# Hybrid attention block on 8 cores: key projection ahead of values, three value banks, joined turns, head folds on GpSimd

## The chip, the cores and the metric

The kernel runs on the 8 cores of one Trainium2 chip, each core with its own slice of the rows and no exchange between cores. The metric is the device time of the slowest core, in microseconds (us). TensorE is written PE, VectorE DVE, ScalarE ACT, GpSimd POOL, and the engine that issues most DMAs SP, as the profile writes them.

## The reference

An input x of 2048 rows by 128 columns goes through four residual steps. Cut to what matters:

```python
x = x + attn_a(layernorm(x))   # attention over all 2048 rows, 16 heads of 8 columns, rotary q and k
x = x + ffn(layernorm(x))      # xr, xk mix a row with the row before it; sigmoid(xr Wr) * (relu(xk Wk)^2 Wv)
x = x + attn_b(layernorm(x))   # per row, attention of its 16 heads over one another (scores 16 x 16)
x = x + ffn(layernorm(x))
```

In attn_a, `softmax(q k^T / sqrt(8)) v` is taken per head over all 2048 keys and projected by Wp. In attn_b the scores are `einsum('bshd,bsgd->bshg', q, k)`, one 16 x 16 table for each row, so there are no keys of other rows.

## The kernel before, in words

Each core owns 256 rows (two tiles of 128) and needs keys and values of all 2048. So the first stage, about 34 us long, is done by every core for all rows, in four chunks of 512: load x, layer norm, turn it on PE (`turn_chunk`), copy it to `xnT` (ACT `copy_turned`), project keys (`keys(c)`, two matmuls of 512 columns, L1206 and L1207), rotate them (DVE `rope_k`, `k_add`, L827 to L835), and project values (`values(c)`, four matmuls into PSUM bank 6, L1224, copied by ACT `copy_v`, L572). All four chunks of values share bank 6, so `values(c)` waits until `copy_v(c-1)` is done.

The scores of attn_a are made in bf16 with three-part splits. Keys in f32 are split into high, mid and low parts by ACT (`k_high_part`, `k_mid_part`, L578 and L585) and by POOL (`k_rest_part`, `k_low_part`, L460 and L464), with chunk 2 done on DVE (`k2_rest_part`, `k2_low_part`). The parts are then stacked into `kst`, 48 rows for each head and half of the keys, beside 2 rows of ones: for heads 0 and 1 by PE through a selection matrix (`gather_q`, L1235, and `gather_k(h, n)`, L1250, copied by ACT `fill_q` and `fill_k`, L605), for heads 2 to 15 by DMAs (`stack_k`, L378), half of which SP issues and half POOL, once all low parts are there.

The attention itself follows the list `ORDER`, which `pe_order` writes out and which PE, ACT, and in their own loops DVE and POOL follow. It has 64 items `max` (four for each head): PE makes scores of 128 queries by 1024 keys (`max_scores`, L1362) in banks 4 and 5 or 6 and 7, DVE takes their maximum (L950), and POOL splits it into two bf16 parts (`split_max`). `fold` puts the maximum under the queries (`qmx`, ACT L682), `score` makes the transposed scores (L1398) in a ring of three banks (0, 1, 2), ACT takes the exponential (L691), and `pv` multiplies by values (`product_v`, L1415), two heads (a pair) into one bank as four strips of 32 partitions, two strips for each head, half of the keys each. At the end of a pair ACT copies the sums to `acc_sb` (L699), PE turns them (`turn_output`, L1424: two transposes), ACT copies the four strips of 9 columns to `o_strips` (L706), POOL adds strips two by two (`add_strips`, L493), DVE inverts the denominators (`recip_pair`, L963) and POOL divides (`divide`). Items named `halo` do the two rows before the core's own rows.

In the loop over `ORDER` item 0 of `max` waits for the queries and keys of head 0, and item 1 waits for `copy_v(3)`, since items 1, 3, 5 write bank 6. `gather_k` and `values(3)` are placed among the first items. Between real work `busy(n, ...)` (L1170) issues matmuls of 128 x 128 by 512 on a tile of zeros: 4 ahead of each of three gathers (`WARM_GATHER`), 3 ahead of each of items 0 to 6 and 2 ahead of items 7 to 10 (`WARM_MAX`). ACT loads the table of the exponential in `preload(1, ACT.Exp)` (L559) between `k_mid_part(3)` and `copy_v(3)`.

After the attention come the row steps of 256 rows: `mix(0)`, attn_b and `mix(1)`. In attn_b DVE multiplies queries and keys of all head pairs (`qk_products`, L1075 and L1076), folds 8 slices to 6 (L1079), PE sums the slices by matmuls with the identity (L1575), DVE takes maxima and subtracts (`below_max`), ACT takes the exponential, DVE multiplies by values (`v_first`, `v_rest`, L1091 and L1094), folds 16 slices to 12 (L1097), PE sums them (L1584), DVE sums the exponentials (`head_sums`, L1101) and divides (`divide_ctx`), and PE turns the result (`turn_rows`, L1470). The same is done for the one row before the own ones on 16 partitions (`t_query`, `t_scores`, `t_output` on DVE, three products on POOL, L545 to L551).

## Time and profile before

| what | us |
|---|---|
| median of 2 runs (188.97 to 190.19) | 189.58 |
| the profiled execution, its own time | 189.25 |
| its span, first to last instruction of the slowest core (core 0) | 187.4 |
| spans of the eight cores | 182.6 to 187.4 |
| PE busy on core 0 | 166.5 |
| DVE busy | 128.4 |
| ACT busy | 117.8 |
| POOL busy | 60.8 |

The profiled execution's time is 1.85 us longer than its longest span; that lies around the span. Busy times are of the whole span. They average three stages with different limits: up to about 50 us the attention is being prepared, from there to about 144 us it runs through the 16 heads, and the rest is the row steps. An engine's idle time matters only where it is the one that is waited for.

### The profile page before, as it was taken

How to read it: one execution, taken by the hardware profiler on the slowest of the kernel's cores; microseconds unless marked ns; L12 is line 12 of the kernel's file. 1: busy time of each engine (PE TensorE's matmuls, PEld its weight loads, DVE VectorE, ACT ScalarE, POOL GpSimd, SP SyncE). 2: the span in 40 equal slices, each digit the busy share in tenths (PEclk: the TensorE clock that was granted, in tenths of full speed). 3: DMA queues.
4: the chain of work that ended last, by engine and by line, in shares of the span. 5: the costliest groups of instructions: out<-in, count | busy, mean ns of one | idle time of the engine just before them, and what ended most of it. 6: DMA issues, size and time to landing. Idle time of an engine off the chain costs nothing.

```text
span 187.4 us, 3684 instructions; the slowest of 8 cores (182.6 to 187.4 us)
## 1 busy us (share of the span) xinstructions
PE 166.5 (89%) x1364; PEld 73.2 (39%) x1367; DVE 128.4 (68%) x238; ACT 117.8 (63%) x244; POOL 60.8 (32%) x129
## 2 busy tenths in 40 slices
PE   7998797789987999999999999999888898987883
PEld 2355453112123333343433333333233383576542
DVE  3799572255294998979799897997501446999642
ACT  3674637110179998989989899898983844314151
POOL 8858504700440444323754445220110002010000
PEclk9999999555699999999999999999999999999999
DMA  5960132443534422012221122000000000000000
GB/s 121 248 191 16 31 101 61 40 58 45 67 53 63 67 35 21 8 20 21 25 19 15 11 21 25 2 5 0 3 0 3 0 0 0 0 0 3 0 0 28
DMA packets 5016, 6.69 MB, mean 36 GB/s; under 512 B 1914, under 2 KB 3084, under 8 KB 4996
## 3 DMA queue, kind: packets, MB, share of 16 engines
q1 hardware_dynamic: 3432, 5.09, 12.6%
q0 software_dynamic: 1568, 1.38, 7.1%
q8 instruction: 11, 0.18, 0.4%
q14 instruction: 5, 0.04, 0.1%
HBM read 3.38 MB, written 0.33 MB: 20 GB/s over the span
## 4 chain that ended last, share of the span: by engine, by line
PE 66%; ACT 17%; DVE 11%; issue 4%; DVEq 0%
PE psum L1415 16%; PE psum L1362 10%; PE psum L1398 10%; PE psum L1170 9%; ACT probs L691 6%; ACT L559 3%; PE psum L1250 2%; ACT probs L613 2%; PE psum L1380 2%; PE psum L1424 2%; PE psum L1224 2%; PE psum L1206 1%; PE psum L1207 1%; DVE probs L1075 1%; DVE probs L1091 1%
## 5 line engine op out<-in xcount | busy, mean ns | idle before, releaser
L950 DVE TENSOR_REDUCE mpart<-psum 128x1 f32<-128x1024 f32 x64 | 76.1, 1219 | 22.2 <-PE psum L1362 22.0
L691 ACT ACTIVATE probs<-psum 128x512 f32<-128x512 f32 x128 | 69.6, 596 | 8.0 <-PE psum L1398 5.5
L1415 PE MATMUL psum<-probs,v 128*32 128x256 f32 x512 | 40.0, 390 | 0.0
L1398 PE MATMUL psum<-qmx,kst 50*128 50x256 bf16 x256 | 25.0, 270 | 2.7 <-ACT probs L691 1.2
L1362 PE MATMUL psum<-kst,qst 50*128 50x512 bf16 x128 | 26.0, 404 | 0.0
L378 POOL DMA_DIRECT2D kst<-k_parts x42 | 24.4, 590 | 1.0 <-POOL k_parts L464 0.8
L1170 PE MATMUL psum<-acc_sb 128*128 128x512 bf16 x52 | 19.7, 508 | 4.9 <-ACT v L572 2.6
L484 POOL CAST nmax_p<-nmax 128x4 bf16<-128x4 f32 x16 | 3.2, 202 | 58.9 <-DVE nmax L957 58.9
L1362 PEld LDWEIGHTS psum<-kst,qst 50*128 50x128 bf16 x128 | 6.2, 93 | 28.7 <-issue 27.4
L1415 PEld LDWEIGHTS psum<-probs,v 128*32 128x32 f32 x512 | 10.8, 108 | 12.4 <-issue 11.1
L1398 PEld LDWEIGHTS psum<-qmx,kst 50*128 50x128 bf16 x256 | 9.4, 93 | 13.0 <-ACT probs L691 7.6
L605 ACT ACTIVATE kst<-psum,cols 114x512 bf16<-114x512 f32 x4 | 2.7, 687 | 15.4 <-PE psum L1250 15.4
L1170 PEld LDWEIGHTS psum<-acc_sb 128*128 128x128 bf16 x55 | 5.1, 114 | 15.8 <-issue 9.6
L559 ACT ACT_TABLE_LOAD x8 | 10.3, 1283 | 0.9 <-PEq L1707 0.7
L682 ACT CAST qmx<-psum 114x256 bf16<-114x256 f32 x16 | 6.0, 373 | 6.1 <-PE psum L1383 5.6
L1481 PE MATMUL psum<-kst 114*128 114x512 bf16 x36 | 9.5, 380 | 0.2
L1584 PE MATMUL psum<-probs,const 128*128 128x128 f32 x48 | 6.4, 284 | 2.2 <-DVE probs L1097 1.7
L963 DVE RECIPROCAL o_rden<-o_sum 128x4 f32<-128x4 f32 x7 | 1.2, 177 | 8.6 <-POOL o_sum L493 8.6
L1584 PEld LDWEIGHTS psum<-probs,const 128*128 128x128 f32 x48 | 5.7, 191 | 3.1 <-DVE probs L1097 2.0
L537 POOL TENSOR_TENSOR xa<-xa,w_late 128x256 f32<-128x256 f32 x1 | 0.7, 726 | 18.4 <-DVE xnh L1012 18.4
L1575 PE MATMUL psum<-probs,const 128*128 128x256 f32 x24 | 5.7, 388 | 0.8 <-DVE probs L1075 0.8
L1224 PE MATMUL psum<-w_early,xnT 128*128 128x128 f32 x32 | 4.5, 284 | 1.7 <-ACT v L572 1.7
(205 smaller groups left out, 217.5 us busy)
## 6 DMA issues: line engine op xcount, KB each, us to landing
x<-in_x SPq DMA_DIRECT2D x4, 256.0 KB, 4.8
w_late<-in_w_late SPq DMA_DIRECT2D x1, 832.0 KB, 6.0
kst<-k_parts SPq DMA_DIRECT2D x14, 48.0 KB
kst<-k_parts POOLq DMA_DIRECT2D x14, 48.0 KB, 2.6
kst<-k_parts SPq DMA_DIRECT2D x14, 32.0 KB
kst<-k_parts POOLq DMA_DIRECT2D x14, 32.0 KB, 2.7
qst<-q_scratch SPq DMA_DIRECT2D x2, 168.0 KB
qst<-q_scratch SPq DMA_DIRECT2D x2, 112.0 KB
```

What stands on the lines that cost most here:

```text
L378: queue.dma_start(kst[a + first:a + first + n * HD, h, :], k_parts[h * HD:(h + 1) * HD, part, half].rearrange("r n t -> r (n t)").unsqueez ...
L559: act.activation(warm[:, n:n + 1], eps[:], func)
L682: act.copy(qmx[0:ALL_ROWS, h % 2, :], psum[0:ALL_ROWS, n % SLOTS, 0:OWN]).then_inc(ring_taken, 1)
L691: act.activation(probs[:, (h // 2) % 2, h % 2, KT_ITEM * g:KT_ITEM * (g + 1), :].rearrange("p t n -> p (t n)"), bank(n % SLOTS), ACT.Exp, ...
L950: dve.tensor_reduce(mpart[:, h % 2, qt, n:n + 1], max_banks(i), AX_X, ALU.max).then_inc(max_taken, 1)
L1170: pe.matmul(to, warm_rows[:, 0:to.shape[0]], warm_rows[:], start=True, stop=True)
L1224: last = pe.matmul(bank(V_BANK)[:, i * P:(i + 1) * P], xnT[:, at:at + P], w_early[:, WV, :], start=True, stop=True)
L1362: last = pe.matmul(max_banks(i)[:, half * CHUNK:(half + 1) * CHUNK], qst[a:b, h, qt * P:(qt + 1) * P], kst[a:b, h, n * CHUNK:(n + 1) * CHU ...
L1398: last = pe.matmul(bank((first + half) % SLOTS)[:, k * OWN:(k + 1) * OWN], kst[a:b, h, t * P:(t + 1) * P], qmx[a:b, h % 2, :], start=True, ...
L1415: last = pe.matmul(acc_strips(pair)[STRIP * s:STRIP * (s + 1), :], v32[:, t, 2 * pair + e, :], probs[:, pair % 2, e, t, :], start=(it == 0 ...
L1481: pe.matmul(bank(7), kst[0:ALL_ROWS, 1, 0:P], kst[0:ALL_ROWS, 1, 0:CHUNK], start=True, stop=True)
L1584: last = pe.matmul(bank(4 if t == 0 else 3, 0, P), ident, prod[:, 2 + t, g * P:(g + 1) * P], start=(g == 0), stop=(g == HV_SLICES - 1))
```

## The change

Four groups of edits:

- The first stage. `keys(3)` is issued ahead of `values(1)`. Values go to banks 6, 2, 3, 2, and `values(1)`, `values(2)`, `values(3)` move between the first items of `max`, as do the gathers. Item 1 waits for the first value copy only (and for the halo's query, which moves to bank 6). The `busy` matmuls around the gathers go, and of those ahead of items 0 to 10 two each stay at items 3, 5, 7 and 9. ACT loads the exponential's table after `deviation(3)`, and its splits and copies take another order. Chunk 2 of the keys is split by POOL like the others, so the two DVE operations go.
- The turn of a pair. The two transposes become two ordinary f32 matmuls of `acc_sb` with a constant `join` of 18 columns that adds the strips of a head while they are turned. ACT copies 36 columns straight to `o_sum`; `o_strips` and the addition on POOL (for the last pair on DVE) go. `recip_pair` waits for ACT's copy.
- attn_b. `fold_qk` of both tiles and `fold_v(0)` go to POOL. POOL also takes the sums of the exponentials and the sums of the one-row part, as trees of halvings, each step of which waits for the step before it. DVE keeps the products, `below_max`, `fold_v(1)`, the reciprocals and the divisions.
- ACT takes `t_exp` after both exponentials of attn_b.

The diff, cut to its core (semaphore names and declarations left out):

```diff
-WARM_UP, WARM_TURN, WARM_KEYS, WARM_GATHER, WARM_MAX = 10, 2, 2, 4, (3, 2)
+WARM_UP, WARM_TURN, WARM_KEYS, WARM_MAX = 10, 2, 2, 2
...
-N_CONST = 2 * P + HR + 2 * HALO
+C_JOIN = C_EXCH + HALO
+N_CONST = C_JOIN + 2 * VW
...
-V_BANK = 6
+V_BANKS = (6, 2, 3, 2)
...
+        h_tree = kst[:, 2, 0:QT * H * H].bitcast(F32).rearrange("p (n h g) -> p n h g", n=QT, h=H)
...
-                if c == 3:
-                    pool.wait_ge(k_mid, 2)
-                    pool.wait_ge(k_low, 2)
+                if c >= 2:
+                    pool.wait_ge(k_mid, c - 1)
+                    pool.wait_ge(k_low, c - 1)
                 pool.tensor_tensor(rest[:, c % 2, :], kf[:, cs], parts_of(0, c), ALU.subtract).then_inc(k_rest, 1)
...
-            for c in (0, 1, 3):
-                k_rest_part(c)
-                k_low_part(c)
-            pool.wait_ge(k2_low, 1)
-            pool.wait_ge(k_low, CHUNKS - 1)
+            k_rest_part(0)
+            k_low_part(0)
+            k_rest_part(1)
+            k_low_part(1)
+            k_rest_part(2)
+            k_rest_part(3)
+            k_low_part(2)
+            k_low_part(3)
+            pool.wait_ge(k_low, CHUNKS)
...
-            def add_strips(pair):
-                pool.wait_ge(ring_taken, RING_AT["turn", pair] + 1)
-                strips = o_strips[:].rearrange("p q (e s) v -> p q e s v", s=2)
-                if pair >= 1:
-                    pool.wait_ge(attn_ready, pair)
-                pool.tensor_tensor(o_sum[:], strips[:, :, :, 0, :], strips[:, :, :, 1, :], ALU.add).then_inc(o_summed, 1)
...
+            def fold_qk(t):
+                a, b, c = (n * H * H for n in (QK_HALF, QK_SLICES, HD))
+                pool.wait_ge(qk_second, t + 1)
+                pool.tensor_tensor(prod[:, t, a:b], prod[:, t, a:b], prod[:, t, b:c], ALU.add).then_inc(qk_folded, 1)
+            def fold_v(t):
+                a, b, c = (n * P for n in (HV_HALF, HV_SLICES, H))
+                pool.wait_ge(hv_second, t + 1)
+                pool.tensor_tensor(prod[:, 2 + t, a:b], prod[:, 2 + t, a:b], prod[:, 2 + t, b:c], ALU.add).then_inc(
+                    hv_folded, 1)
+            steps = [0]
+            def halve(views, op):
+                for n, (to, a, b) in enumerate(views):
+                    if n > 0:
+                        pool.wait_ge(pool_step, steps[0])
+                    last = pool.tensor_tensor(to, a, b, op)
+                    if n < len(views) - 1:
+                        last.then_inc(pool_step, 1)
+                        steps[0] += 1
+                return last
+            def halvings(src, tmp, to):
+                n = src.shape[-1] // 2
+                views = [(tmp[:, :, 0:n], src[:, :, 0:n], src[:, :, n:2 * n])]
+                while n > 1:
+                    n //= 2
+                    views.append((tmp[:, :, 0:n] if n > 1 else to, tmp[:, :, 0:n], tmp[:, :, n:2 * n]))
+                return views
+            def head_sums(t):
+                pool.wait_ge(he_ready, t + 1)
+                halve(halvings(he[:, t, :].rearrange("p (h g) -> p h g", h=H), h_tree[:, t],
+                               h_sum[:, t, :].unsqueeze(2)), ALU.add).then_inc(h_sum_ready, 1)
+            def t_query():
+                pool.wait_ge(t_copied, 1)
+                pool.tensor_tensor(t_view(0), t_qkv[:, 0:P].rearrange("p (d h) -> p h d", h=H), dmask[:],
+                                   ALU.mult).then_inc(t_diag, 1)
+                pool.wait_ge(t_diag, 1)
+                by_d = t_view(0).rearrange("p h d -> p d h")
+                halve(halvings(by_d, by_d, t_q[:].unsqueeze(2)), ALU.add).then_inc(t_q_ready, 1)
+                pool.wait_ge(t_q_ready, 1)
+                pool.tensor_tensor(t_view(1), t_qkv[:, P:2 * P].rearrange("p (d g) -> p g d", g=H),
+                                   t_q[:].unsqueeze(1).to_broadcast([H, H, HD]), ALU.mult).then_inc(t_qk, 1)
+                pool.wait_ge(t_qk, 1)
+                halve(halvings(t_view(1), t_view(1), t_s[:].unsqueeze(2)), ALU.add).then_inc(t_s_ready, 1)
+            def t_values():
+                pool.wait_ge(t_e_ready, 1)
+                pool.tensor_tensor(t_view(2), t_qkv[:, 2 * P:3 * P].rearrange("p (g d) -> p g d", d=HD),
+                                   t_e[:].unsqueeze(2).to_broadcast([H, H, HD]), ALU.mult).then_inc(t_pv, 1)
+                pool.wait_ge(t_pv, 1)
+                by_d = t_view(2).rearrange("p g d -> p d g")
+                halve(halvings(by_d, by_d, t_o[:].unsqueeze(2)), ALU.add).then_inc(t_o_ready, 1)
+            fold_qk(0)
+            fold_qk(1)
+            t_query()
+            head_sums(0)
+            fold_v(0)
+            head_sums(1)
+            t_values()
...
             deviation(3)
+            preload(1, ACT.Exp)
             k_high_part(0)
             copy_turned(2)
             q_high_part()
             k_mid_part(0)
+            k_high_part(1)
             copy_turned(3)
-            k_high_part(1)
+            q_mid_part()
             copy_v(0)
-            q_mid_part()
             k_mid_part(1)
             k_high_part(2)
-            copy_v(1)
             fill_q()
-            k_mid_part(2)
             fill_k(0, 0)
             k_high_part(3)
-            copy_v(2)
+            k_mid_part(2)
+            copy_v(1)
             fill_k(1, 0)
             k_mid_part(3)
-            preload(1, ACT.Exp)
+            copy_v(2)
+            fill_k(0, 1)
             copy_v(3)
-            fill_k(0, 1)
             fill_k(1, 1)
...
-            def copy_strips(pair):
+            def copy_joined(pair):
                 n = RING_AT["turn", pair]
                 act.wait_ge(ring_ready, n + 1)
                 if pair >= 1:
-                    act.wait_ge(o_summed, pair)
-                act.copy(o_strips[:], bank(n % SLOTS, 0, OWN).rearrange("p (q s e) -> p q s e", q=QT, e=STRIP)[:, :, :, 0:VW]
-                         ).then_inc(ring_taken, 1)
+                    act.wait_ge(attn_ready, pair)
+                act.copy(o_sum[:].rearrange("p q e v -> p (q e v)"), bank(n % SLOTS, 0, QT * 2 * VW)).then_inc(ring_taken, 1)
...
-            def k2_rest_part():
-                dve.wait_ge(k_high, 3)
-                dve.wait_ge(turned, 1)
-                dve.tensor_tensor(rest_of(2), kf[:, 2 * CHUNK:3 * CHUNK], parts_of(0, 2), ALU.subtract).then_inc(k2_rest, 1)
-            def k2_low_part():
-                dve.wait_ge(k_mid, 3)
-                dve.tensor_tensor(parts_of(2, 2), rest_of(2), parts_of(1, 2), ALU.subtract).then_inc(k2_low, 1)
...
-                dve.wait_ge(o_summed, pair + 1)
+                dve.wait_ge(ring_taken, RING_AT["turn", pair] + 1)
...
-            strips = o_strips[:].rearrange("p q (e s) v -> p q e s v", s=2)
-            dve.tensor_tensor(o_sum[:], strips[:, :, :, 0, :], strips[:, :, :, 1, :], ALU.add).then_inc(o_summed, 1)
-            dve.wait_ge(o_summed, pair + 1)
...
-            t_query()
             v_first(0)
             below_max(1)
-            t_scores()
             v_rest(0)
             v_first(1)
+            t_limit()
+            v_rest(1)
+            fold_v(1)
+            invert_sums(0)
+            invert_sums(1)
             t_output()
-            v_rest(1)
-            head_sums(0)
-            head_sums(1)
             divide_ctx(0)
...
-                else:
-                    pe.wait_ge(v_copied, c)
+                if c == 1:
+                    pe.wait_ge(k_roped, 3)
+                if c == 2:
+                    pe.wait_ge(k_roped, CHUNKS)
+                if c == 3:
+                    pe.wait_ge(v_copied, 2)
...
-                    last = pe.matmul(bank(V_BANK)[:, i * P:(i + 1) * P], xnT[:, at:at + P], w_early[:, WV, :],
+                    last = pe.matmul(bank(V_BANKS[c])[:, i * P:(i + 1) * P], xnT[:, at:at + P], w_early[:, WV, :],
...
-                pe.wait_ge(k_low, 2 + n)
-                if n == 1:
-                    pe.wait_ge(k2_low, 1)
+                pe.wait_ge(k_low, 2 + 2 * n)
...
             values(0)
             keys(2)
             turn_chunk(3)
-            values(1)
             keys(3)
...
-                    pe.wait_ge(v_copied, CHUNKS)
+                    pe.wait_ge(v_copied, 1)
+                    pe.wait_ge(qh_step, 1)
...
-                if i <= PER_HEAD + LEAD:
-                    busy(WARM_MAX[i > LEAD], max_banks(i)[:, 0:CHUNK])
+                if i in (3, 5, 7, 9):
+                    busy(WARM_MAX, max_banks(i)[:, 0:CHUNK])
...
                 for q in range(QT):
-                    last = pe.transpose(bank(n % SLOTS, q * P, (q + 1) * P), acc_sb[:, q * P:(q + 1) * P], ident)
+                    last = pe.matmul(bank(n % SLOTS, q * 2 * VW, (q + 1) * 2 * VW), acc_sb[:, q * P:(q + 1) * P], join,
+                                     start=True, stop=True)
...
-            busy(WARM_GATHER, bank(1))
+            project_qh()
             gather_q()
-            project_qh()
-            values(2)
-            busy(WARM_GATHER, bank(1))
             gather_k(0, 0)
-            busy(WARM_GATHER, bank(1))
+            values(1)
             for o in ORDER:
                 if o[0] == "max":
-                    if o[1] == 4:
-                        gather_k(0, 1)
                     max_scores(o[1])
                     if o[1] == 0:
                         gather_k(1, 0)
+                    if o[1] == 1:
+                        values(2)
+                    if o[1] == 3:
+                        gather_k(0, 1)
                         values(3)
-                    if o[1] == 5:
+                    if o[1] == 4:
                         gather_k(1, 1)
...
+    for strip in range(4):
+        for v in range(VW):
+            const[strip * STRIP + v, C_JOIN + strip // 2 * VW + v] = 1.0
```

The first place is PE's order from the turn of the last chunk (L1194) to the second item of `max` (L1362). In these rows `128x128 x4` with `w_early,xnT` is a chunk of values, the pairs of `128x512` are keys, `128x2` the halo's query, `stack_sel` rows are gathers, `kst,qst` an item of `max`, and `acc_sb` rows the zeros of `busy`. Before:

```order
L1194 MATMUL psum<-const,probs 128x128 x4
L1224 MATMUL psum<-w_early,xnT 128x128 x4
L1206 MATMUL psum<-xnT,w_early 128x512
L1207 MATMUL psum<-xnT,w_early 128x512
L1170 MATMUL psum<-acc_sb 128x512 x4
L1235 MATMUL psum<-q_parts,stack_sel 128x256 x6
L1272 MATMUL psum<-xnT,w_early 128x2
L1273 MATMUL psum<-xnT,w_early 128x2
L1224 MATMUL psum<-w_early,xnT 128x128 x4
L1170 MATMUL psum<-acc_sb 128x512 x4
L1250 MATMUL psum<-k_parts,stack_sel 64x512 x6
L1170 MATMUL psum<-acc_sb 128x512 x7
```

And in the changed kernel, where the same lines have other numbers (turn L1213, keys L1225 and L1226, values L1247, gathers L1258 and L1271, items of `max` L1383):

```order
L1213 MATMUL psum<-const,probs 128x128 x4
L1225 MATMUL psum<-xnT,w_early 128x512
L1226 MATMUL psum<-xnT,w_early 128x512
L1292 MATMUL psum<-xnT,w_early 128x2
L1293 MATMUL psum<-xnT,w_early 128x2
L1258 MATMUL psum<-q_parts,stack_sel 128x256 x6
L1271 MATMUL psum<-k_parts,stack_sel 64x512 x6
L1247 MATMUL psum<-w_early,xnT 128x128 x4
L1383 MATMUL psum<-kst,qst 128x512 x2
L1271 MATMUL psum<-k_parts,stack_sel 64x512 x6
L1383 MATMUL psum<-kst,qst 128x512 x2
```

The keys of chunk 3 now follow the turn directly. The first item of `max` has two chunks of values ahead of it (`values(0)`, above the piece, and `values(1)`), where it had three, and the matmuls of zeros in this stretch are gone.

The second place is ACT's order around the end of the preparation: copies of values (L572), stacked keys (L605), splits (L578, L585), and the load of the table. Before:

```order
L572 COPY v<-psum 128x64x8
L605 ACTIVATE kst<-psum,cols 114x512
L585 CAST k_parts<-probs 128x512
L559 ACT_TABLE_LOAD
L559 ACTIVATE warm<-eps 128x1
L572 COPY v<-psum 128x64x8
```

In the changed kernel (values L623, stacked keys L653, splits L629 and L633):

```order
L629 CAST k_parts<-kf 128x512
L633 CAST k_parts<-probs 128x512
L623 COPY v<-psum 128x64x8
L653 ACTIVATE kst<-psum,cols 114x512
L633 CAST k_parts<-probs 128x512
L623 COPY v<-psum 128x64x8
L653 ACTIVATE kst<-psum,cols 114x512
L623 COPY v<-psum 128x64x8
L653 ACTIVATE kst<-psum,cols 114x512
```

The table load is gone from here (it is now ACT's row after the last `std`), and copies of values alternate with stacked keys.

The third place is DVE's order in attn_b from its first product to the last fold. Before, with folds as `probs<-probs`:

```order
L1075 TENSOR_TENSOR probs<-kf,psum 128x1024
L1076 TENSOR_TENSOR probs<-kf,psum 128x1024
L1079 TENSOR_TENSOR probs<-probs 128x512
L1075 TENSOR_TENSOR probs<-kf,psum 128x1024
L1076 TENSOR_TENSOR probs<-kf,psum 128x1024
L1079 TENSOR_TENSOR probs<-probs 128x512
```

In the changed kernel the same stretch of DVE, up to the maximum:

```order
L1107 TENSOR_TENSOR probs<-kf,psum 128x1024
L1108 TENSOR_TENSOR probs<-kf,psum 128x1024
L1107 TENSOR_TENSOR probs<-kf,psum 128x1024
L1108 TENSOR_TENSOR probs<-kf,psum 128x1024
L1113 TENSOR_REDUCE h_nmax<-psum 128x16
```

The two folds of 512 elements left DVE; on POOL they now stand ahead of its one-row products, which are followed there by 19 smaller halvings and one more fold.

## Rows read from the trace of the kernel before

**Rows 1.** Spans and granted clock, cores 0, 2 and 6.

```profile
core 0: 187.4 us, clock 0.952
...
core 2: 182.6 us, clock 0.989
...
core 6: 185.1 us, clock 0.989
```

**Rows 2.** Page part 2, core 0 in 40 slices of 4.7 us: granted TensorE clock; DMA GB/s.

```profile
PEclk9999999555699999999999999999999999999999
...
GB/s 121 248 191 16 31 101 61 40 58 45 67 53 63 67 35 21 8 20 21 25 19 15 11 21 25 2 5 0 3 0 3 0 0 0 0 0 3 0 0 28
```

**Rows 3.** Timeline, PE, core 0: start, us, line, operands, count [idle before, releaser].

```profile
15.86 1.07 PE L1206 MATMUL psum<-xnT,w_early 128*128 128x512 f32 x2
...
19.90 1.16 PE L1224 MATMUL psum<-w_early,xnT 128*128 128x128 f32 x8 [1.68 <-ACT v L572]
...
26.73 0.83 PE L1250 MATMUL psum<-k_parts,stack_sel 32*64 32x512 bf16 x6
...
29.18 0.39 PE L1362 MATMUL psum<-kst,qst 50*128 50x512 bf16 x2
...
34.01 1.06 PE L1170 MATMUL psum<-acc_sb 128*128 128x512 bf16 x2 [2.59 <-ACT v L572]
...
52.29 0.39 PE L1398 MATMUL psum<-qmx,kst 50*128 50x256 bf16 x4 [0.46 <-ACT qmx L682]
```

**Rows 4.** Timeline, PE, core 2.

```profile
29.75 0.39 PE L1362 MATMUL psum<-kst,qst 50*128 50x512 bf16 x2
...
34.19 0.82 PE L1170 MATMUL psum<-acc_sb 128*128 128x512 bf16 x3 [2.19 <-ACT v L572]
...
47.35 0.39 PE L1398 MATMUL psum<-qmx,kst 50*128 50x256 bf16 x4 [0.46 <-ACT qmx L682]
```

**Rows 5.** Timeline, ACT, core 0.

```profile
18.26 0.59 ACT L568 COPY xnT<-psum 128x512 f32<-128x512 f32 x1 [0.52 <-PE psum L1194]
...
31.58 1.28 ACT L559 ACT_TABLE_LOAD   x1
...
32.98 0.57 ACT L572 COPY v<-psum 128x512 f32<-128x512 f32 x1
```

**Rows 6.** Timeline, DVE, core 0.

```profile
24.27 0.69 DVE L835 TENSOR_TENSOR kf<-probs,psum 128x512 f32<-128x512 f32 x1
...
29.61 1.23 DVE L950 TENSOR_REDUCE mpart<-psum 128x1 f32<-128x1024 f32 x1 [1.99 <-PE psum L1362]
```

**Rows 7.** Timeline, POOL, core 0.

```profile
15.93 1.16 POOL L460 TENSOR_TENSOR probs<-kf,k_parts 128x512 f32<-128x512 f32 x1
...
33.55 3.62 POOL L378 DMA_DIRECT2D kst<-k_parts  x6 [0.76 <-POOL k_parts L464]
```

**Rows 8.** Page part 6: DMA issues, KB each, us from issue to landing.

```profile
kst<-k_parts POOLq DMA_DIRECT2D x14, 48.0 KB, 2.6
```

**Rows 9.** Timeline, PE, core 0, a halo product and a turn.

```profile
92.11 0.61 PE L1328 MATMUL psum<-const,h_out 128*128 128x2 f32 x4
...
93.87 0.41 PE L1424 MATMUL psum<-const,acc_sb 128*128 128x128 f32 x2
```

**Rows 10.** Timeline, DVE, core 0, the two query folds of attn_b.

```profile
160.74 0.69 DVE L1079 TENSOR_TENSOR probs<-probs 128x512 f32<-128x512 f32 x1
...
163.73 1.04 DVE L1079 TENSOR_TENSOR probs<-probs 128x512 f32<-128x512 f32 x1
```

**Rows 11.** Timeline, POOL, core 0.

```profile
133.85 0.22 POOL L486 TENSOR_TENSOR nmax_p<-nmax,nmax_p 128x4 bf16<-128x4 f32 x1
...
163.72 0.50 POOL L545 TENSOR_TENSOR t_prod<-t_qkv,dmask 16x128 f32<-16x128 f32 x1 [4.60 <-ACT t_qkv L771]
```

**Rows 12.** Timeline, PE, core 0, end of attn_b.

```profile
170.52 3.18 PE L1584 MATMUL psum<-probs,const 128*128 128x128 f32 x24 [1.14 <-DVE probs L1097]
...
174.22 1.16 PE L1584 MATMUL psum<-probs,const 128*128 128x128 f32 x8 [0.52 <-DVE probs L1097]
```

81 lines of the change are left out of this document (25 added, 56 removed).

## The prediction

> **What bounds the kernel now.** I read four views, in this order. First the spans by core: the kernel's time is that of the slowest core, here core 0 with 187.4 us, while core 2 needs 182.6 and core 6 185.1 [rows 1]. The profiled execution took 189.25 us, so 1.85 us lie around the longest span; it is 0.2% below the median of 189.58. The reader should see at once that core 0 has a lower mean clock than the others. Second, the slices of the page show where: its granted clock is at the half level, 1.2 GHz, in three slices from about 33 to 47 us and in most of the next, and at 2.4 GHz everywhere else [rows 2].
>
> Third, the timeline of PE. On core 0 it stands idle for 2.59 us until 34.01, until ACT has copied the last values, and comes back at half speed: two zero matmuls take 1.06 us where on core 2, after 2.19 us idle, three take 0.82 [rows 3, 4]. The first `score`, from which the list runs at full pace, starts at 52.29 on core 0 and at 47.35 on core 2, which is 0.6 us later at item 0 (29.75 against 29.18). So some 5.5 us of core 0's time are the low clock. Fourth, ACT: ahead of that last copy (32.98) stands the table load of 1.28 us [rows 5], and PE needs all four chunks of values for item 1 of `max`, though item 1 only needs their bank. From item 0 to the first score the kernel spends 18 to 23 us in which no engine is full.
>
> From there to 144 us PE sets the pace (in the chain of waits it follows itself from item to item), ACT is close behind, DVE has slack. In attn_b DVE and PE alternate.
>
> **The first stage.** I lay out the new order on core 0's clock. `keys(3)` no longer waits for `values(1)` and the copy of `values(0)`; it starts when the last turned chunk is copied, 18.26 + 0.59 = 18.85 [rows 5]. Before it started at 20.9, one chunk of values after 19.90, and the last rotated keys were done at 24.27 + 0.69 = 24.96, which is 4.06 later [rows 3, 6]. So they are done at 22.9 now.
>
> POOL's splits: chunk 2 is added, two operations of 1.16 us [rows 7]. The chain starts at 15.93; rest, cast by ACT (0.6, as the copies of 512 in rows 5, and 0.1 of handover), low, and again for chunk 1 ends at about 22.0; rest of chunk 2 at 23.2; rest of chunk 3 waits for ACT's high part (keys at 22.9; the copy of stacked keys ahead of it, 0.6, ends at 23.6; then 0.6) and runs from 24.2 to 25.4; two lows end at 27.7. This is what `gather_k(0, 1)` and all stacking DMAs wait for.
>
> PE, with 0.83 for a gather, 1.0 for values, 0.35 for an item of `max` (0.39 less overlap), and 0.27 for each zero matmul [rows 3, 4]: keys to 20.6, the halo query and queries to 21.9, gather 22.9, values(1) 23.9, item 0 24.3, gather 25.1, item 1 25.4, values(2) 26.4, item 2 26.8, item 3 with two zeros 27.5, gather 27.7 to 28.5, values(3) 29.5, item 4 29.8, gather 30.6, item 5 with two zeros 31.4. The halo scores stand next; four products of 512 lie between a gather (0.83) and a chunk of keys (2 x 0.88 [rows 3]), I take 1.1; items 6 and 7 end at 33.6. DVE, with 1.23 an item [rows 6], takes item 5 by 32.6, and join, split, fold and copy follow, four short steps of 0.4 each (between the 0.22 of rows 11 and the 0.59 of rows 5). First score at 34.2. The new wait of item 1, for the halo's rotation, has all of PE behind it; DVE does that rotation right after the last keys, by about 23.5, so it is met.
>
> That is 18.1 us earlier than core 0's 52.29, and 12.5 earlier than core 2's 47.35 - 0.6. The second is the gain of a core without the long half-speed stretch. What hides things here: the table load goes into ACT's idle time before the first keys are rotated and costs nothing there; on the old path it was 1.28. Bounds: if every handover of some twenty costs 0.1 more, 10.5; if the low clock that also core 2 shows briefly was worth 1.5 beyond what I count, 14. Core 6 started 2.6 us later than core 2 by its span and keeps that, so it is last now: -12.5.
>
> **The stacking DMAs.** They start 5 us earlier (POOL issued at 33.55, six issues in 3.62 [rows 7]) and land 2.6 us after issue [rows 8]; now 28.4 + 1.9 + 2.6 = 32.9 for head 2, wanted by item 8 at about 35. A head is 192 KB, 3.3 us at the 58 GB/s of the slice from 37.5 us [rows 2]. I take no wait. The other bound: if they landed as late after the first issue as item 8 came before (about 15 us), PE would wait 8 us.
>
> **The turns.** Each of the eight changes from two transposes (0.41) to two f32 matmuls, each in two passes; the nearest row is the halo product of the same shape with 2 columns, four passes in 0.61 [rows 9]. The 18 columns instead of 128 don't pay, since the loads of weights bound it. +0.2 on PE, which sets the pace: 7 x 0.19 = +1.3. The lower bound is -0.1 each, if columns counted. POOL's addition and DVE's wait for it go, but PE hardly waits for DVE there, so 0 (bound -1). ACT's copy now waits for POOL's division of the pair before, with all exponentials behind it; that division comes two items (2.7 us) earlier, so nothing is lost. The last pair: +0.2 for the turn, -0.2 for DVE's addition. Sum +1.3.
>
> **attn_b.** DVE loses two query folds (0.69, and 1.04 where POOL worked beside it [rows 10, 11]), one value fold and five reductions. But the sum on PE does not come that much earlier: the slices of tile 1 queue behind those of tile 0 and the one-row projection. What is late next is `fold_v(0)` on POOL: fold one at 160.8, fold two from 163.04 (163.73 less 0.69) to 164.2, then three products of 0.5 [rows 11] (one after it) and eleven halvings between 0.22 and 0.5, with 0.08 for each step's wait: about 169.2, and the fold 170.4. PE's second batch started at 170.52 [rows 12]: gain 0.1. The last batch waited 0.52 for DVE's second fold; DVE is a microsecond ahead now: gain 0.5. The one-row sum on POOL ends near 173.8, and the last column product needs it by 174.7. Sum -0.6; from -1.6 (POOL's steps no longer than 0.3) to +1.0 (0.5 each, with the fold at 171.9).
>
> The row shows a fold of 128x512 at 0.69 on DVE and 1.16 for an operation of the same size on POOL [rows 7, 10]. The Trainium skill, GPSIMD Engine Reference, section Engine selection, says of elementwise work with two inputs that it belongs on VectorE, GpSimd being about twice as slow, and of sums along the free dimension that they do too. By that rule the move of folds and sums loses, and attn_b comes out at the +1.0; by the row it still gains, since DVE was the one waited for. The trace agrees with the rule on the ratio (1.7).
>
> **Sum.** -12.5 + 1.3 - 0.6 = -11.8. On core 6: 185.1 - 11.8 = 173.3; core 0 has 187.4 - 18.1 + 0.7 = 170.0. With 1.85 around it 175.2 us, against 189.25 of the same execution.
>
> **Rivals.**
> 1. The clock falls again. 33 matmuls of zeros go around gathers and maxima, 8 stay. For it: the long stretch of core 0 lasted about 17 us although PE was busy, so coming back is not sure; eight cores must all stay clear. Against it: it fell for long behind 2.59 us of idle time, at most briefly behind 2.19 (mean clock 0.989 [rows 1]), and not behind 1.68 at 19.90 [rows 2, 3, 4], and the longest idle time in my order is 0.8. Price: core 0's 5.5 us, so 180.5. The Trainium skill, TensorE: Matmul & The Clock Gate, section What's actually happening, has it that activity releases the throttle and idleness brings it back; by that rule removing the filler is what could bring this about, and the trace agrees that it fell behind idle stretches alone.
> 2. POOL is late in attn_b (the +1.0 above): 176.8.
> 3. The stacks land late: up to 8 us, 183.2.
> 4. Slower than before: the clock falls where PE alone bounds, in the 100 us of the list, and does not come back soon. There a microsecond at 1.2 GHz costs up to half of itself. From 29 us of it on, the gain is gone (14.4 / 0.5); for 45 us it would be 175.2 + 22.5 = 197.7. Against it: at 2.4 GHz the whole list ran in before without a fall [rows 2].
> 5. The change doesn't do what it says, since item 1 still waits for a late copy: its only copy is that of values(0), done near 19.6, so I give it nothing.
>
> **Chances.** Forecast 0.66, clock 0.16, POOL 0.08, stacks 0.06, slower 0.04. The time is that of the forecast, 175.2. Its own bounds are 172.5 to 178; the clock case takes the range to 181.5, and below I leave 172. Two per cent, about what a measurement of this kernel can tell from no change, is 3.8 us: faster means under 185.8. All but rival 4 and the end of rival 3 lie there: faster 0.93, within 2% 0.03, slower 0.04.
>
> **What would show it.** Right: the first score near 34 on core 0; no idle time of PE over 1 us between 19 and 34; full clock throughout; a turn at 0.6 and each pair 0.2 longer; PE's last batch of L1584's successor without a wait; core 6 or 7 last. Wrong: half clock in the slices from 20 to 45 us; PE waiting at item 8 for DMAs; POOL's fold of values later than 171; a first score after 37.

## The result, and the profile after

The changed kernel takes 179.31 us (median of 11 runs, 176.84 to 191.39), the kernel before 189.35 on the same chip; the ratio is 0.943, with 0.937 to 0.948 as its 95% interval. Some executions are in a slower state, most plainly the one at 191.39, in which two cores show a granted clock of about 0.82; the ratios, here and below, leave these out, the medians count all. Predicted were 175.2 us, 172 to 181.5. The profiled execution took 177.24: 175.4 for the slowest core and 1.84 around it. The first view is again the spans by core, here of the changed kernel:

```profile
core 0: 175.4 us, clock 0.977
core 1: 173.4 us, clock 0.969
core 2: 174.7 us, clock 0.961
...
core 4: 172.3 us, clock 0.970
...
core 6: 171.7 us, clock 0.990
```

Seven of the eight clocks are at 0.980 or below, where cores 2 and 6 of before had 0.989 [rows 1]. The page's slices of the slowest core (4.4 us each) show one place:

```profile
PEclk9999999999569999999999999999999999999998
```

The long half-speed stretch from 33 us [rows 2] is gone, and a shorter one stands between 44 and 51. The timeline of PE on core 4, which started 0.25 us later than core 0 of the kernel before, shows the whole first stage and what follows (start, us, line, operands, count, idle time before and what ended it):

```profile
19.14 1.12 PE L1225 MATMUL psum<-xnT,w_early 128*128 128x512 f32 x2 [0.67 <-ACT xnT L619]
...
24.05 0.39 PE L1383 MATMUL psum<-kst,qst 50*128 50x512 bf16 x2
...
34.70 0.39 PE L1419 MATMUL psum<-qmx,kst 50*128 50x256 bf16 x4 [0.47 <-ACT qmx L730]
35.06 0.27 PE L1310 MATMUL psum<-const,h_max 128*1 128x128 f32 x1
35.29 0.39 PE L1383 MATMUL psum<-kst,qst 50*128 50x512 bf16 x2
36.35 0.39 PE L1419 MATMUL psum<-qmx,kst 50*128 50x256 bf16 x4 [0.67 <-ACT h_row L710]
36.68 0.77 PE L1189 MATMUL psum<-acc_sb 128*128 128x512 bf16 x2
37.38 0.61 PE L1383 MATMUL psum<-kst,qst 50*128 50x512 bf16 x2
...
39.68 0.61 PE L1419 MATMUL psum<-qmx,kst 50*128 50x256 bf16 x4 [0.72 <-ACT probs L739]
...
42.40 1.09 PE L1328 MATMUL psum<-const,probs 128*128 128x128 f32 x4 [0.31 <-ACT probs L715]
...
47.34 0.39 PE L1383 MATMUL psum<-kst,qst 50*128 50x512 bf16 x2
...
56.05 0.59 PE L1446 MATMUL psum<-const,acc_sb 128*128 128x18 f32 x4 [0.31 <-ACT probs L739]
...
128.84 0.59 PE L1446 MATMUL psum<-const,acc_sb 128*128 128x18 f32 x4 [0.54 <-issue]
...
145.32 1.99 PE L1597 MATMUL psum<-probs,const 128*128 128x256 f32 x8 [0.82 <-DVE probs L1107]
...
156.16 3.84 PE L1606 MATMUL psum<-probs,const 128*128 128x128 f32 x32 [1.55 <-POOL probs L546]
160.12 0.38 PE L1610 MATMUL psum<-v,t_ctx 16*128 16x1 f32 x2
```

The reader sees three things. The first score comes at 34.70 in place of 47.35 to 52.29 [rows 3, 4], and item 8 at 35.29 waits for no DMA. From 36.7 to 47 us every matmul takes longer (an item 0.61 in place of 0.39), at a granted clock of 0.50 from 38 to 46 us, though PE never stood idle for even one microsecond. And the second batch of value slices waits 1.55 us for POOL's fold.

Such lines exist for every core, so the span can be cut at the same instructions. In us, from the second product of the third keys on:

| stretch | before, core 2 | before, core 6 | after, core 4 | after, core 0 |
|---|---|---|---|---|
| start to the third keys | 17.34 | 19.95 | 17.01 | 19.82 |
| to the first score | 30.01 | 30.01 | 17.69 | 17.87 |
| to the first turn | 18.84 | 18.84 | 21.35 | 21.30 |
| to the last turn | 72.10 | 72.11 | 72.79 | 72.79 |
| to the first query slice of attn_b | 16.40 | 16.40 | 16.48 | 16.48 |
| to the one-row column product | 15.68 | 15.67 | 14.80 | 14.80 |
| to the end | 12.23 | 12.12 | 12.18 | 12.34 |
| span | 182.6 | 185.1 | 172.3 | 175.4 |

Within the changed kernel the stretches agree to 0.2 us from core to core, most to 0.03, but for three: the start, the one from the first score to the first turn (the ramp, below), and the one ahead of attn_b, which is 17.2 to 17.4 on cores 1, 2 and 5. In the ramp all eight cores are over the 18.84 of before: 19.97 to 22.74. The clock falls on all eight, but not at one place: some 2 us behind the first score on cores 4 and 7, 4 us behind it on core 5, and about 7 us behind it, around the halo's turn, on the other five. So the first stage gives 12.3, attn_b 0.9, the turns take 0.7, and the ramp takes back 1.1 to 3.9.

### The profile page after: what moved, and what is told of

Same layout as the page of the kernel before. It is cut to its first block, busy times and chain, and to the rows that moved or that the text cites. A ratio compares the mean times of both kernels' runs of the same rounds, so it can differ in the third digit from the quotient of the medians.

```text
span 175.4 us, 3651 instructions; the slowest of 8 cores (171.7 to 175.4 us)
## 1 busy us (share of the span) xinstructions
PE 158.6 (90%) x1348; PEld 74.0 (42%) x1350; DVE 122.8 (70%) x227; ACT 117.8 (67%) x244; POOL 70.5 (40%) x146
## 4 chain that ended last, share of the span: by engine, by line
PE 67%; ACT 11%; POOL 9%; DVE 7%; issue 4%; POOLq 0%; DVEq 0%
PE psum L1436 19%; PE psum L1383 11%; PE psum L1419 11%; PE psum L1189 5%; ACT probs L739 5%; PE psum L1446 3%; ACT L610 2%; PE psum L1195 2%; PE psum L1401 2%; PE psum L1247 2%; PE psum L1271 2%; POOL t_prod L556 1%; DVE probs L1107 1%; POOL k_parts L463 1%; PE psum L1503 1%
## 5 line engine op out<-in xcount | busy, mean ns | idle before, releaser
L1436 PE MATMUL psum<-probs,v 128*32 128x256 f32 x512 | 40.9, 397 | 0.0
L1419 PE MATMUL psum<-qmx,kst 50*128 50x256 bf16 x256 | 25.7, 277 | 3.8 <-ACT probs L739 1.2
L1383 PE MATMUL psum<-kst,qst 50*128 50x512 bf16 x128 | 25.6, 397 | 0.0
L1383 PEld LDWEIGHTS psum<-kst,qst 50*128 50x128 bf16 x128 | 6.2, 93 | 26.0 <-issue 20.3
L1189 PE MATMUL psum<-acc_sb 128*128 128x512 bf16 x20 | 8.5, 554 | 1.5 <-DVE acc_sb L921 1.2
L1606 PE MATMUL psum<-probs,const 128*128 128x128 f32 x48 | 5.9, 279 | 1.7 <-POOL probs L546 1.6
L442 POOL TENSOR_SCALAR probs<-x,rstd,shift 128x128 f32<-128x128 f32 x11 | 5.0, 471 | 5.8 <-DVE shift L862 5.7
L1446 PE MATMUL psum<-const,acc_sb 128*128 128x18 f32 x32 | 4.7, 262 | 1.8 <-ACT probs L739 0.9
L847 DVE BATCH_NORM_STATS2 stats<-x 128x6 f32<-128x128 f32 x16 | 3.4, 278 | 3.6 <-DMA x<-in_x 3.6
L1446 PEld LDWEIGHTS psum<-const,acc_sb 128*128 128x128 f32 x32 | 4.2, 190 | 4.0 <-ACT probs L739 2.3
```

Source lines behind the costliest of these rows:

```text
L1189: pe.matmul(to, warm_rows[:, 0:to.shape[0]], warm_rows[:], start=True, stop=True)
L1383: last = pe.matmul(max_banks(i)[:, half * CHUNK:(half + 1) * CHUNK], qst[a:b, h, qt * P:(qt + 1) * P], kst[a:b, h, n * CHUNK:(n + 1) * CHU ...
L1419: last = pe.matmul(bank((first + half) % SLOTS)[:, k * OWN:(k + 1) * OWN], kst[a:b, h, t * P:(t + 1) * P], qmx[a:b, h % 2, :], start=True, ...
L1436: last = pe.matmul(acc_strips(pair)[STRIP * s:STRIP * (s + 1), :], v32[:, t, 2 * pair + e, :], probs[:, pair % 2, e, t, :], start=(it == 0 ...
L1446: last = pe.matmul(bank(n % SLOTS, q * 2 * VW, (q + 1) * 2 * VW), acc_sb[:, q * P:(q + 1) * P], join, start=True, stop=True)
L1606: last = pe.matmul(bank(4 if t == 0 else 3, 0, P), ident, prod[:, 2 + t, g * P:(g + 1) * P], start=(g == 0), stop=(g == HV_SLICES - 1))
```

## The experiments

Twelve kernels. The medians of single kernels scatter by about 1 us, since the slowest of eight cores decides; so effects under a microsecond are read from the stretches, which are the same on all cores. "Full ramp" counts the cores whose ramp takes 18.8 to 18.9.

| kernel | median us | ratio to before [95%] | full ramp |
|---|---|---|---|
| before | 189.35 | | 8 of 8 |
| after | 179.31 | 0.943 [0.937, 0.948] | 0 of 8 |
| e1 zeros at items 8, 10 | 176.73 | 0.929 [0.909, 0.949] | 4 of 8 |
| e2 all zeros of the maxima | 183.03 | 0.970 [0.960, 0.980] | 5 of 8 |
| e3 old turns | 177.40 | 0.935 [0.923, 0.948] | 0 of 8 |
| e4 old attn_b | 177.68 | 0.938 [0.925, 0.950] | 0 of 8 |
| e5 before, less zeros | 190.93 | 1.016 [1.000, 1.033] | 0 of 8 |
| e6 old first stage | 189.73 | 1.001 [0.993, 1.009] | 8 of 8 |
| e7 no zeros in maxima | 178.14 | 0.944 [0.937, 0.952] | 0 of 8 |
| e8 zeros in the gaps too | 175.71 | 0.922 [0.907, 0.937] | 8 of 8 |
| e9 = e8 + old turns | 174.96 | 0.924 [0.918, 0.930] | 8 of 8 |
| e10 = e9 + two zeros at the start | 172.30 | 0.911 [0.906, 0.916] | 8 of 8 |
| e11 values ahead of last keys | 184.84 | 0.977 [0.969, 0.984] | 0 of 8 |
| e12 table load late | 179.42 | | 0 of 8 |

### The clock in the ramp: e1, e2, e5, e7, e8

My theory after the result: between the first scores the change took the zeros of items 8 and 10 away, and the idle time there, short as each piece is, lets the clock fall.

e1 puts them back:

```diff
-                if i in (3, 5, 7, 9):
+                if i in (3, 5, 7, 8, 9, 10):
```

> Theory: the changed kernel's half clock between 36 and 50 us comes of the zero matmuls that are gone between the first scores (items 8 and 10 of max; only item 9 keeps them). Put back at 8 and 10, with the rest left alone, the stretch from first score to first turn goes from 20.0 to 21.4 us back to about 18.9 on most cores, the mean clocks to 0.99, and the median from 179.3 to about 177. Rival A, the zeros that are gone ahead of the first score matter too: the clock still falls, and the time stays at 179 to 180. Rival B, the clock falls here by chance, whatever PE does: no change of the clock, time +0.3.

The median fell to 176.7. Four cores kept full clock and took 18.8 us, four did not (20.0 to 22.6). The timeline of PE in e1, core 4, whose mean clock is 0.999:

```profile
36.62 0.39 PE L1419 MATMUL psum<-qmx,kst 50*128 50x256 bf16 x4
...
39.42 0.39 PE L1419 MATMUL psum<-qmx,kst 50*128 50x256 bf16 x4 [0.84 <-ACT probs L739]
...
41.93 0.63 PE L1328 MATMUL psum<-const,probs 128*128 128x128 f32 x4 [0.53 <-ACT probs L715]
```

Two idle gaps, 0.84 and 0.53, are left. The four cores that lost the clock have the same two gaps (core 1 0.41 in place of 0.53) and lost it 6 to 7 us behind the first score, around the wait of 0.53 for the halo's turn. So the zeros matter, but these four are only enough on half of the cores. The ratios alone would not show it: 0.909 to 0.949 overlaps with the changed kernel's 0.937 to 0.948.

e2 has all zeros of the maxima as before (`if i <= PER_HEAD + LEAD`, three up to item 6, then two). They are 21 more, 17 of them ahead of the first score; the expectation counted 19 and 15.

> All zeros of the maxima as in the kernel before (three at items 0 to 6, two at 7 to 10), 19 more than in the changed kernel, 15 of them ahead of the first score at 0.27 us each. Theory: the clock is held as with the ramp's zeros alone, and the first score comes 2 to 4 us later, so 178 to 181. Rival A: only here does the clock hold at 0.99 on all cores, and the time is below that of the ramp's zeros alone in spite of the longer queue.

The first score came 3.75 us later (21.45 from the third keys in place of 17.7), and five of eight cores kept the ramp. So rival A's condition (only here on all cores) did not come about. The zeros ahead of the first score cost 0.22 each; whether they help the ramp at all, 5 against 4 cores can't tell.

e5 is the kernel before without the four zeros at items 8 and 10 (`if i <= LEAD + 1 or i == 9`).

> The kernel before without its four zeros at items 8 and 10, nothing else changed. Theory: the half clock now shows between the first scores and the first turn here too, that stretch goes from 18.84 to 20 to 21.3 us on most cores, and the median rises from 189.35 by 1 to 2.5. Rival A: the zeros ahead still hold it, 18.8 us and no change of the time. Rival B: no change either.

All eight cores fell to half speed in the ramp and took 20.13 to 22.81 in place of 18.84. In e5, core 2, the line of the zeros shows where:

```profile
48.59 0.40 PE L1398 MATMUL psum<-qmx,kst 50*128 50x256 bf16 x4 [0.60 <-ACT h_row L662]
48.92 0.72 PE L1170 MATMUL psum<-acc_sb 128*128 128x512 bf16 x2
49.58 0.61 PE L1362 MATMUL psum<-kst,qst 50*128 50x512 bf16 x2
```

It is the same place as on core 4 of the changed kernel, behind an idle gap of 0.6; seven cores of e5 fell there and core 6 some 5 us later. This one edit, made alone, brings the fall into the ramp of the kernel before; the median moved less than the ramp (1.016, 1.000 to 1.033), since the slowest of eight cores decides, and in the kernel before that can be one with a long half-speed stretch of its own, as core 0 had [rows 2].

What the four zeros do to the idle time shows in the ramp of the kernel before. Core 2, whose clock stayed full:

```profile
51.80 0.39 PE L1398 MATMUL psum<-qmx,kst 50*128 50x256 bf16 x4 [0.85 <-ACT probs L691]
...
53.40 0.40 PE L1398 MATMUL psum<-qmx,kst 50*128 50x256 bf16 x4 [0.17 <-ACT h_bias L664]
```

All eight cores of before wait 0.46, 0.85, 0.17 and 0.53 us there, and core 0 of the changed kernel 0.46, 0.67, 0.85, 0.71 and 0.53. The longest gap is the same in both. What the missing zeros add is one gap of 0.67 and 0.54 on another.

e7 takes the last eight zeros of the changed kernel away.

> The changed kernel without the eight zeros that it keeps (items 3, 5, 7, 9). Theory: the ramp falls to half clock on all cores as now or for a little longer, the first score comes 0.5 to 1.5 us earlier, and the time is 178.5 to 180. Rival A, the zeros ahead of the first score carry the clock: it falls already between 25 and 35 us, the first score comes later than 36 on a core that starts first, and the time is 181 to 184.

The ramp takes 20.4 to 22.4 on all cores, the first score comes 0.5 earlier (17.18 from the third keys on core 0), the time is 178.1. The clock did not fall between the third keys and the first score on any core, so there the work alone holds it. The eight zeros that the change kept are not what holds it.

e8 adds to e1 two zeros ahead of the fold of head 1 and two ahead of the halo's turn, in the two gaps:

```diff
                 take_slot(n)
+                if h == 1:
+                    busy(WARM_MAX, bank(n % SLOTS))
                 pe.wait_ge(nmax_split, h + 1)
...
                 take_slot(n)
+                busy(WARM_MAX, bank(n % SLOTS))
                 pe.wait_ge(hp_ready, 1)
```

> The changed kernel with zeros at items 8 and 10 and four more, two ahead of the fold of head 1 and two ahead of the halo's turn, where PE stood idle for 0.84 and 0.53 us waiting for ACT. With zeros at items 8 and 10 alone four of eight cores kept the full clock. Theory: what is left of the idle time is what lets the clock fall; now seven or eight of eight cores take 18.8 to 19.0 us from first score to first turn, and the median is about 175.5. Rival: the clock falls on the cores by something else than PE's idle time here, half of them again, 176.7; or the new zeros delay head 1, and all take 19.5.

All eight cores took 18.80. e9 and e10 have the same zeros, and with them 24 of 24 cores keep the full clock in the ramp. The busy time by stretch says how little it is; first core 4 of the changed kernel (columns: us, PE, its loads, DVE, ACT, POOL busy, granted clock, DMA share, GB/s):

```profile
35.00:40.00 5.00, 3.60 (x24) 1.29 (x22) 3.83 (x5) 3.64 (x8) 2.60 (x6) 0.70 0.63 64
40.00:45.00 5.00, 4.25 (x36) 1.66 (x32) 2.15 (x2) 4.00 (x10) 0.00 (x0) 0.50 0.38 52
```

and the same stretches of core 3 in e10:

```profile
35.00:40.00 5.00, 4.19 (x30) 1.46 (x30) 4.37 (x6) 3.83 (x9) 3.23 (x8) 1.00 0.64 69
40.00:45.00 5.00, 4.74 (x52) 1.83 (x50) 3.05 (x4) 4.72 (x11) 0.30 (x2) 1.00 0.34 45
```

In the first pair PE looks busy (4.25 of 5) because it is slow: it did 36 matmuls where the other did 52, its added zeros included.

### The parts by themselves: e3, e4, e6

e3 is the changed kernel with the transposes and the strips' addition of before, e4 with the folds and sums of attn_b on DVE, e6 with the first stage of before.

> The changed kernel with the turns of the kernel before: two transposes, copy of the strips by ACT, addition by POOL (DVE for the last pair). Theory: the stretch of seven turns goes from 72.79 back to 72.10 us and the last turn is 0.2 shorter, in sum 0.8 less on every core, so about 178.5 against 179.3. Rival: the longer turn is hidden in part and the strips' addition is late somewhere, less than 0.3 either way.

72.10 for the seven turns and 16.40 behind the last, on all eight cores: 0.69 and 0.08 less. At full clock the ramp is 0.04 longer with the old turns (18.84 in e9, 18.80 in e8). So the new turns cost 0.7 on every core.

> The changed kernel with attn_b of the kernel before: all folds, sums and halvings on DVE. Theory: from the first query slice on PE to the one-row product 15.68 us again instead of 14.80, 0.9 more on every core, so about 180.2. Rival: what POOL costs in the changed kernel is as large as what it takes off DVE, and the difference is under 0.3.

15.67 to 15.68 on all eight cores in place of 14.80: POOL's share of attn_b is worth 0.87. The median, 177.7, doesn't show it; with its own interval of 0.925 to 0.950 it is no evidence either way.

> The first stage of the kernel before (order, bank of values, splits, zeros, table load) with the new turns and the new attn_b. Theory: first score near 47.4 on a core that starts early, 18.84 to the first turn, 72.79 for the seven, 14.80 for attn_b, so 0.1 less than the kernel before: 189.2. Rival, the parts lean on one another (POOL free in the list, the folds earlier): over 1 us away from that, either way.

18.79, 72.79 and 14.80 are there as expected, on all cores, and the ratio to the kernel before is 1.001. The parts add, and all of the net gain is the first stage's.

### What makes the first stage short: e11, e12

e11 moves `values(1)` back ahead of `keys(3)`, in its new bank.

> The changed kernel with the second chunk of values ahead of the last keys again, in its new bank. Theory: the last keys start 1.0 to 1.3 us later (one chunk of values, and the wait for the rotated keys of chunk 2), and with POOL's splits behind them the first score comes 1.0 to 1.3 later: from the third keys to the first score 18.8 in place of 17.71. So the order alone is about a tenth of the first stage's gain of 12.3. Rival: POOL's splits are late anyway, and the first score moves by less than 0.4.

Neither was right: 184.8 us. On cores 0, 2 and 4 the first score came 1.95 us later (19.65 from the third keys), half as much again as I expected. On the other five it was 22.3 to 27.0, because the clock fell. e11, core 3, timeline of PE:

```profile
24.56 1.16 PE L1247 MATMUL psum<-w_early,xnT 128*128 128x128 f32 x8 [1.79 <-DVE kf L881]
...
30.17 0.39 PE L1384 MATMUL psum<-kst,qst 50*128 50x512 bf16 x2 [0.88 <-ACT kst L653]
30.49 1.48 PE L1271 MATMUL psum<-k_parts,stack_sel 32*64 32x512 bf16 x6
...
45.25 0.61 PE L1384 MATMUL psum<-kst,qst 50*128 50x512 bf16 x2
...
48.28 0.39 PE L1420 MATMUL psum<-qmx,kst 50*128 50x256 bf16 x4 [0.46 <-ACT qmx L730]
```

PE stands idle for 1.79 us, then 0.88, and from 30.5 until past 45 most matmuls take 1.6 to 1.8 times as long. So the order of keys and values is worth 1.95 us at full clock, and up to 9.3 where the clock falls. That the gaps bring the fall is an inference: cores 0, 2 and 4 have the same two, 1.79 and 0.88, and kept the clock up to the first score; the changed kernel has neither, and none of its cores lost it there.

e12 loads ACT's table of exponentials where the kernel before does.

> The changed kernel with ACT's table of exponentials loaded where the kernel before does it, ahead of the last copies of values. Theory: 1.28 us of ACT stand ahead of the copy of values(2), on which values(3), the third fill of stacked keys and the halo's scores hang, so the first score comes 0.8 to 1.3 later, 18.5 to 19.0 from the third keys. Rival: ACT has slack there in the new order, under 0.3.

The rival holds: 17.70 from the third keys, as in the changed kernel. e12, core 2, ACT:

```profile
26.40 1.28 ACT L610 ACT_TABLE_LOAD   x1
27.69 0.20 ACT L610 ACTIVATE warm<-eps 128x1 f32<-128x1 f32 x1
27.80 0.57 ACT L623 COPY v<-psum 128x512 f32<-128x512 f32 x1
28.59 0.69 ACT L653 ACTIVATE kst<-psum,cols 114x512 bf16<-114x512 f32 x1 [0.22 <-PE psum L1271]
```

With values in three banks nothing waits for the copy behind the load. The load's move is worth nothing once the banks are there. What it cost in the old order was not run.

So of the 12.3 us of the first stage e11 accounts for 1.95, and e2 shows that the 17 zeros ahead of the first score would cost 3.75. The rest, some 6.6 us if the two add, belongs to the three banks, the zeros around the gathers, their new places and POOL's splits together; no run takes these apart.

### The better version: e9, e10

e9 is e8 with the old turns, e10 is e9 with 12 zeros at the start in place of 10.

> The two edits that each took time off the changed kernel, together: the zeros at items 8 and 10 and in the two idle gaps, and the turns of the kernel before. Theory: stretches of 18.8 (first score to first turn, all cores), 72.10 (seven turns), 16.40 (last turn to first query slice, none of the eight at 17.2 to 17.5 as three in eight had with the new turns) and 14.80; span 168.7 on a core whose clock is full from the start, median 174.8. Rival: POOL's additions and the zeros disturb one another, the ramp falls to half clock again on some cores, 176 to 177.

> As the kernel with gap zeros and old turns, with 12 zeros at the start in place of 10 (0.42 us each at half speed), so that PE doesn't stand idle until the table of angles lands. In each kernel one to four of eight cores start the last keys 2 to 4 us later than the others, with table products of 2.73 us or first keys of 1.91 in place of 1.46 and 1.02. Theory: idle time ahead of the table lets the clock fall there; with it filled at most one core is late, and the median is 1.5 less, 173.3. Rival: the clock is only late in rising, as many late cores as before, and all cores 0.3 to 0.6 later: 175.2.

e9: 18.84, 72.1, 14.8 on all cores, and 175.0 us; ahead of attn_b three cores are still at 17.3 to 17.5, so that dip is not the new turns' alone. e10: 172.3 us, 7.0 below the changed kernel by the medians and 6.0 by the ratios (0.911 against 0.943, of 189.35). Its cores are 168.6 to 170.4 in the profile; over its six runs one span of 48 is above 171, in e9 14 of 48. What it changes is the head. Core 0 of the changed kernel:

```profile
5.60 2.74 PE L1195 MATMUL psum<-probs 24*128 24x512 bf16 x6
...
11.88 1.91 PE L1225 MATMUL psum<-xnT,w_early 128*128 128x512 f32 x2
```

and core 0 of e10:

```profile
6.32 1.46 PE L1207 MATMUL psum<-probs 24*128 24x512 bf16 x6
...
9.92 1.02 PE L1237 MATMUL psum<-xnT,w_early 128*128 128x512 f32 x2
```

In the 13 profiles with 10 zeros, 43 of 104 cores ran some of the first keys at half speed, and came to the third keys at 18.0 to 21.6 us, the others at 16.4 to 18.3; with 12 zeros none of eight did. Which of two reasons it is stays open. Core 0 above had no gap and came up late; core 0 of e9 had come up and fell again near 8.8 us. With 12 zeros neither is seen on the eight cores of the one trace.

## Why the prediction was right, and where not

The time lies in the range, but the case that the forecast described did not come about. 179.3 is 4.1 above the forecast's 175.2 and outside its own bounds of 172.5 to 178. The range holds it only because rival 1, with a chance of 0.16, had widened it to 181.5, and that rival came about, at 1.1 to 3.9 us a core in place of the 5.5 it was priced at. (Its time should also have read 180.7, 175.2 + 5.5, and not 180.5.) That is luck as much as foresight. Of the signs of being wrong two came: half clock between 20 and 45 us, and on core 0 a first score after 37, at 37.69, because its head was late. Step by step, against the last core predicted (core 6, 185.1 - 11.8 = 173.3) and the one found (core 0, 175.4):

- **The first stage, -12.5.** Right: 30.01 to 17.69 is -12.3 on core 4, -12.1 on core 0. The order laid out instruction by instruction gave 34.2, measured 34.70 on a core 0.25 later. POOL's last low part was to end at 27.7; the timeline of POOL on core 4 has it at 27.72, and the DMAs follow, with no wait at item 8:

```profile
25.46 2.26 POOL L463 TENSOR_TENSOR k_parts<-probs,k_parts 128x512 bf16<-128x512 f32 x2
28.04 3.61 POOL L378 DMA_DIRECT2D kst<-k_parts  x6 [0.31 <-POOL k_parts L463]
```

  The prediction puts the table load at 1.28 on the old path, outside its sum. e12 shows only that in the new order its place is worth nothing.
- **Full clock throughout.** This is the step that failed. I gave rival 1 a chance of 0.16, with the argument that the clock had fallen only behind idle times of over 2 us and that my order had none above 0.8. The gaps were as small as I said (0.46 to 0.85), and the clock fell all the same, on all eight cores: 1.1 to 3.9 us, 2.5 on core 0. The argument didn't hold in the kernel before either. On its core 3 the clock was full behind the idle time of 2.19, and fell behind one of 0.88:

```profile
35.02 0.82 PE L1170 MATMUL psum<-acc_sb 128*128 128x512 bf16 x3
...
39.19 1.15 PE L1170 MATMUL psum<-acc_sb 128*128 128x512 bf16 x3 [0.88 <-ACT kst L605]
...
40.81 1.46 PE L1170 MATMUL psum<-acc_sb 128*128 128x512 bf16 x3
```

  Core 5 did the same. So the longest gap was the wrong thing to look at. The zeros of items 8 and 10 decide in the ramp, as e5 shows in the kernel before, and e8, with four more, undoes the fall. How much idle time is too much the runs don't say: with the gaps of before, 0.46, 0.85, 0.17 and 0.53, the clock held on 16 of 16 cores behind the old first stage; behind the new one it held on 9 of 16 (e1, e2), and core 5 of e1 and cores 4 and 5 of e2, which lost it, have the same four gaps to 0.01. It fell behind the first score, where my sum has no term at all. The Trainium skill, TensorE: Matmul & The Clock Gate, section A second HAM failure mode: psum-queue depth-cycling, describes a kernel in which "the PE micro-idles between MM groups frequently enough that HAM oscillates" (HAM is its name for the monitor that sets TensorE's clock). By that, frequent short gaps are enough, and these traces agree: no gap in the changed kernel's ramp is over 0.85 us.
- **The turns, +1.3.** Mis-sized: +0.7. The turn itself takes 0.59 in place of 0.41, as predicted; but a pair gets only 0.10 longer: 0.13 to 0.14 around the four turns that PE reaches with a wait, 0.04 to 0.06 around the three that it reaches without. I took PE to set the pace for the whole of it. Where the rest is caught up was not followed.
- **attn_b, -0.6.** Mis-sized: -0.88. POOL's fold of values was predicted 10.8 us behind the first query slice on PE (170.4 against 159.63 there), and ends 10.78 behind it, at 156.10:

```profile
154.84 1.26 POOL L546 TENSOR_TENSOR probs<-probs 128x512 f32<-128x512 f32 x1
```

  So the second batch starts where it did, and what is gained comes behind it: 0.83 from there to the one-row product in place of the 0.5 of the last batch's wait. The fold takes 1.26 on POOL against 0.69 on DVE [rows 10]. The Trainium skill, GPSIMD Engine Reference, section Engine selection, would keep it on VectorE; the trace agrees on the ratio (1.8), and e4 shows that the move still gains 0.87, as DVE was the engine waited for.
- **Core 6 or 7 last.** Wrong: core 0 was. I took the late start of cores 6 and 7 for theirs; it is half speed in the head, on other cores each time.
- **The stacks late, slower than before, change without effect.** None of these rivals came about.

The slowest span is 2.1 above the forecast's: ramp +2.5, first stage +0.4, tail +0.2, start -0.1, turns -0.5, attn_b -0.3 (each rounded). The median lies 2.1 higher still. The last core of such a run has 177.4 to 177.5 us. In the profile of e12 four cores have 177.4 to 177.6; cores 3 and 4 among them combine a late head (third keys at 20.03 and 19.91), a ramp of 22.8, and 17.2 ahead of attn_b. That the cores of the median runs do the same is an inference from span and mean clock (0.961), for their traces were not kept.

## What to carry to other kernels

Before filler is taken out, list every idle piece that remains around it, not only the longest, and look also behind the place that gets shorter. Even the same gaps did not give the same clock on every core, so put the filler back with some to spare and look at all cores. Zeros put where an engine waits anyway were free here (the ramp takes 18.80 in e8, as on the full cores of e1): ten of them (four at items 8 and 10, four in the gaps, two at the start) took 7 us off the median together with the old turns. Taking out the eight that the change had kept lost nothing. With eight cores, cut each core's span at the same instructions: edits of 0.1 to 0.9 us were plain there, and lost in the medians.

## What was not expected of the hardware

- In the first 14 us of core 0 of the changed kernel the first keys take 1.91 us and the table products 2.74, as at half speed, while the granted clock of the same time reads 1.00. There the durations tell the clock and the record doesn't:

```profile
0.00:14.00 14.00, 12.81 (x29) 4.56 (x30) 6.95 (x42) 7.25 (x12) 9.77 (x17) 1.00 0.68 187
```

- In one execution of one program the clock falls in different places of the ramp and for different times: near 2, 4 or 7 us behind the first score, at a cost of 1.1 to 3.9 us. The five cores on which it falls near 7 have 1.1 to 1.3 three times, and 2.5 and 3.9. The same zeros in the ramp keep 16 of 16 cores at full clock with the old first stage (before, e6) and 9 of 16 with the new one (e1, e2). Why is open.
- Ahead of attn_b the stretch is 17.1 to 17.5 in place of 16.4 on 29 of 72 cores with the new turns and on 5 of 40 with the old. What causes it was not settled.
